# The last channel group of the up projection leaves PSUM through ScalarE, and GpSimd adds it to the up sum

**Profile.** How to read it: one execution, slowest core, us unless ns; L and a number is a source line. 1 busy time by engine, 2 the same in 40 slices (tenths; PEclk the granted TensorE clock), 3 DMA queues, 4 the chain that set the end, 5 groups by cost and what they waited for, 6 DMA issues and landing times.

```text
span 1613.9 us, 21991 instructions
## 1 busy us (share of the span) xinstructions
PE 1496.3 (93%) x6674; PEld 1160.2 (72%) x6674; DVE 1245.3 (77%) x1998; ACT 859.7 (53%) x1452; POOL 748.7 (46%) x795
## 2 busy tenths in 40 slices
PE   6776489999999999999999999999999999999997
PEld 2333368888887888788877888887877777777785
DVE  2336577888878797988888797979888796978764
ACT  3452636555564746566554747565554545454543
POOL 3102235454644454554545454645545454546354
PEclk9988599999999999999999999999999999999999
DMA  7414111232313040322323140412222122112110
GB/s 197 137 59 138 62 60 46 78 105 72 112 59 118 21 136 35 107 83 72 111 66 118 38 139 18 144 37 97 87 72 86 53 73 66 66 55 70 46 53 27
DMA packets 79263, 129.87 MB, mean 80 GB/s; under 512 B 15772, under 2 KB 17692, under 8 KB 79144
## 3 DMA queue, kind: packets, MB, share of 16 engines
q1 hardware_dynamic: 79144, 128.45, 24.7%
HBM read 78.08 MB, written 50.34 MB: 80 GB/s over the span
## 4 chain that ended last, share of the span: by engine, by line
PE 69%; DVE 8%; issue 7%; POOL 2%; ACT 1%; POOLq 0%; DVEq 0%; ACTq 0%
PE y_ps L1311 8%; PE y_ps L1313 8%; PE y_ps L1312 8%; PE bank L1298 6%; PE gate_ps L1298 6%; PE up_ps L1298 6%; PE bank L1299 5%; PE gate_ps L1299 5%; PE up_ps L1299 5%; PE bank L1246 5%; PE bank L1251 2%; DVE gate_sum L1009 2%; DVE up_sum L1009 2%; PE bank L1269 2%; PE bank L1277 2%
## 5 line engine op out<-in xcount | busy, mean ns | idle before, releaser
L540 POOL TENSOR_TENSOR up_sum<-up_sum,gate_sum 128x512 f32<-128x512 f32 x176 | 288.6, 1640 | 336.8 <-ACT gate_sum L712 332.6
L547 POOL TENSOR_TENSOR h<-up_sum,h 128x512 fp32r<-128x512 f32 x176 | 229.3, 1303 | 144.0 <-ACT h L718 144.0
L1311 PE MATMUL y_ps<-dn_w,h 128*128 128x512 f32 x704 | 277.0, 393 | 3.1 <-POOL h L547 1.2
L1313 PE MATMUL y_ps<-dn_w,h 128*128 128x512 f32 x704 | 276.1, 392 | 0.0
L1312 PE MATMUL y_ps<-dn_w,h 128*128 128x512 f32 x704 | 275.7, 392 | 0.0
L712 ACT ACTIVATE gate_sum<-gate_sum 128x512 f32<-128x512 f32 x176 | 111.3, 633 | 296.2 <-DVE gate_sum L1009 294.9
L1298 PE MATMUL up_ps<-ffn_x,gu_w 128*128 128x512 f32 x469 | 192.4, 410 | 5.7 <-DVE gate_sum L1009 5.1
L1298 PE MATMUL gate_ps<-ffn_x,gu_w 128*128 128x512 f32 x470 | 192.4, 409 | 5.5 <-DVE gate_sum L1009 4.4
L1298 PE MATMUL bank<-ffn_x,gu_w 128*128 128x512 f32 x469 | 192.1, 410 | 4.8 <-DVE gate_sum L1009 4.1
L718 ACT ACTIVATE h<-up_sum 128x512 fp32r<-128x512 f32 x176 | 111.5, 633 | 159.1 <-POOL up_sum L540 158.8
L1009 DVE SCALAR_TENSOR_TENSOR gate_sum<-bank,gu_scale,gate_sum 128x512 f32<-128x512 f32 x176 | 131.4, 747 | 76.3 <-PE bank L1299 76.2
(11 more groups left out here) (135 smaller groups left out, 2755.3 us busy)
## 6 DMA issues: line engine op xcount, KB each, us to landing
rows<-in_L_attn_u_dram SPq DMA_DIRECT2D x64, 256.0 KB, 4.0
ug_scratch<-ugo SPq DMA_DIRECT2D x64, 256.0 KB, 2.4
chan_p<-ug_scratch SPq DMA_DIRECT2D x64, 256.0 KB, 3.0
xb<-in_L_attn_u_dram SPq DMA_DIRECT2D x64, 256.0 KB, 3.8
xnew_scratch<-xb SPq DMA_DIRECT2D x64, 256.0 KB, 2.0
xb<-xnew_scratch SPq DMA_DIRECT2D x32, 256.0 KB, 4.9
fin<-xnew_scratch SPq DMA_DIRECT2D x32, 256.0 KB, 5.2
out_dram<-xb SPq DMA_DIRECT2D x32, 256.0 KB, 2.0
```

Source lines behind the costliest of these rows:

```text
L540: nc.gpsimd.tensor_tensor(Tu[:, q % 2, :], Tu[:, q % 2, :], Tg[:, q % 2, :], ALU.mult).then_inc(S_["h_ok"], 1)
L547: nc.gpsimd.tensor_tensor(H2[:, q % 2, :], Tu[:, q % 2, :], H1[:, q % 2, :].bitcast(F32), ALU.subtract).then_inc(S_["h2_ok"], 1)
L1311: nc.tensor.matmul(yps[s][:, :], H1[:, q % 2, rows_], V1[:, i, :], start=(i == 0), stop=False)
L1313: nc.tensor.matmul(yps[s][:, :], H2[:, q % 2, rows_], V1[:, i, :], start=False, stop=(i == NCH - 1)).then_inc(S_["d_mm"], 1)
```

**Old kernel.**

- median of 3 runs: 1612.46 us (1612.12 to 1612.72)
- profiled execution: 1615.65 us, its span 1613.9 us
- TensorE matmul (PE), busy: 1496.3 us, 93%
- TensorE weight load (PEld): 1160.2 us, 72%
- VectorE (DVE): 1245.3 us, 77%
- ScalarE (ACT): 859.7 us, 53%
- GpSimd (POOL): 748.7 us, 46%

**Reference program.**

```python
h = _layernorm(x) * (1 + ca) + sa
x = x + ga * _L0_attn_ref(h, a, b, c, d, gate_w, gate_b, d_lr_u, d_lr_v)   # g = sigmoid(h @ gate_w.T + gate_b), scan
h = _layernorm(x) * (1 + cb) + sb
# _L0_ffn_ref, I = 1408, group size 128 along the 512 input channels:
w_gu = _dequant_fp4(gate_up_packed, gate_up_scales, 128)    # [2*1408, 512], one scale per row and group of 128
w_down = _dequant_fp4(down_packed, down_scales, 128)        # [512, 1408]
gate, up = split(h @ w_gu.T)
y = (silu(gate) * up) @ w_down.T
x = x + gb * y / sqrt(mean(y * y) + 1e-6)
```

**Modification.** The up product of k = 3 is no longer added by VectorE. ScalarE copies it, scaled, out of PSUM into a new buffer `up_last` (U3), just ahead of the silu of that chunk; GpSimd adds the buffer to `up_sum`, and then multiplies as before. VectorE's count of sums per chunk falls from 6 to 5, and TensorE waits for the new copy before it reuses that bank. The buffer is single, so a copy waits for the addition of the chunk before.

```diff
-        sb("gap", [P, 704], F32)
+        U3 = sb("up_last", [P, TOK], F32)
+        sb("gap", [P, 192], F32)
...
         def by_dve(q, kind, k):
-            return 6 * q + 2 * (k - 1) + kind + 1
+            return 5 * q + 2 * (k - 1) + kind + 1
...
             def chunk_h(q):
+                pool.wait_ge(S_["u3_ok"], q + 1)
+                pool.wait_ge(S_["ev_v"], by_dve(q, 1, DC - 2))
+                nc.gpsimd.tensor_tensor(Tu[:, q % 2, :], Tu[:, q % 2, :], U3[:, :], ALU.add).then_inc(S_["u3_used"], 1)
                 pool.wait_ge(S_["silu_ok"], q + 1)
-                pool.wait_ge(S_["ev_v"], by_dve(q, 1, DC - 1))
+                pool.wait_ge(S_["u3_used"], q + 1)
                 nc.gpsimd.tensor_tensor(Tu[:, q % 2, :], Tu[:, q % 2, :], Tg[:, q % 2, :],
                                         ALU.mult).then_inc(S_["h_ok"], 1)
...
+            def last_part(q):
+                act.wait_ge(S_["grp_mm"], group(q, 1, DC - 1) + 1)
+                if q:
+                    act.wait_ge(S_["u3_used"], q)
+                nc.scalar.activation(U3[:, :], turn[group(q, 1, DC - 1) % 3][:, :], ACT.Copy,
+                                     scale=gsc[:, NCH + q % NCH, DC - 1:DC]).then_inc(S_["u3_ok"], 1)
...
                     if q:
+                        last_part(q - 1)
                         chunk_silu(q - 1)
...
+            last_part(NQ - 1)
             chunk_silu(NQ - 1)
...
             def add_parts(q, k):
-                for kind in (0, 1):
+                for kind in ((0, 1) if k < DC - 1 else (0,)):
...
                         if k_ == 0:
                             pe.wait_ge(S_["ev_a"], by_act(q_, kind_))
+                        elif k_ == DC - 1 and kind_:
+                            pe.wait_ge(S_["u3_ok"], q_ + 1)
                         else:
                             pe.wait_ge(S_["ev_v"], by_dve(q_, kind_, k_))
```

More of the change, by code:

```diff
@@ L161, in adaln_block_kernel @@
             p_first p_scan carry_ok p_mul yT_ok yT_mm x_new p_stat p_mv p_chain p_rstd p_norm hT2_mm modP_ok x_next
-            x1_ok x2_ok grp_mm ev_a ev_v silu_ok h_ok h1_ok h2_ok d_mm
+            x1_ok x2_ok grp_mm ev_a ev_v u3_ok u3_used silu_ok h_ok h1_ok h2_ok d_mm
             sq_ok rms_a rms_ok y_used out_ok gb_in
```

**Estimate beforehand.** TensorE was taken to bound the chunk loop, with only its waits for VectorE recoverable. From 1612.5 us, 12 us of gain and 3 us of cost gave 1603.5 us, range 1592 to 1614 us.

**Outcome.** Run time went up by 2.4%.

The changed kernel takes 1654.2 us (median of 4 runs, 1651.81 to 1655.9) against 1612.59 us for the kernel before in the same comparison: a ratio of 1.0244, 95% interval 1.0223 to 1.0265. It is 2.4% slower, 42 us. The profiled execution took 1655.9 us, its span 1653.8 us.

What follows compares the result with a forecast made beforehand.

Steps and rivals of the forecast that it cites:

- TensorE is nearly full in ordinary tiles: Chunk loop, tiles before the last four: TensorE has hardly any idle time, 86.85 us busy of 87.
- the gain lies in its waits for VectorE: First chunks of a tile: weight loads wait 41.4 us for VectorE to empty a bank, about 25 us truly lost.
- The gain, put at 12 us: Taking 0.74 us off each of three or four crowded chunks wins back about half of the 25 us.
- The copy: Scaled copy added to ScalarE, about 0.63 us; it moves ScalarE's splits back, within about 3 us against the gain.
- GpSimd's later row scales: Last tiles: GpSimd reaches the row scales later, where VectorE already waits; within about 3 us against the gain.
- the bank of the last up group would come free about 0.5 us earlier: Each chunk's last up group: its bank was said to be free about 0.5 us earlier.
- GpSimd was said to have room: Late tile: GpSimd about 44 us busy of 87, so one more addition of 1.3 to 1.64 us fits.
- the later product: GpSimd's product comes 0.8 to 1.2 us later; down waits until two chunks later, slack 2 us, so mostly no cost.
- The other side: Chunks with row scales and output additions: GpSimd falls behind, about 1 us net per tile, 1628 us; chance of slower 0.16.

**Why the prediction was wrong.**

The prediction was 1603.5 us, range 1592 to 1614; the kernel took 1654.2 us.

**The main cause.** GpSimd's addition of the copied group ahead of the product costs 58 us, as TensorE then waits longer for all three other engines. The changed kernel with that addition alone left out took 1596.0 us, against 1654.2 us with it. The full account: VectorE's relief gives at most 27 us (with the last group's sum, copy and addition all left out the kernel took 1588.66 us, the kernel before 1615.56 us in the same comparison); ScalarE's copy takes 7 back (1588.66 to 1596.0 us); the addition takes 58. Together +38 us, against a ratio of 1.0244, some 40 us.

What TensorE's weight loads waited for from 210 us on, in us, adds up to these differences:

| waits for | before | changed | without the addition | without sum, copy and addition |
|---|---|---|---|---|
| VectorE's sums, to empty a bank | 41.4 | 54.1 | 34.7 | 32.0 |
| VectorE's end of the scan, ahead of transposes | 14.5 | 8.2 | 1.2 | 1.2 |
| VectorE's splits for the gate | 0 | 3.6 | 0 | 0 |
| ScalarE's first copies | 3.6 | 27.8 | 13.7 | 3.6 |
| ScalarE's norms | 6.5 | 7.6 | 4.6 | 4.7 |
| GpSimd's rest (H2), ahead of the down product | 1.6 | 12.6 | 1.8 | 1.6 |

Other waits hardly differ. The addition is the difference between "changed" and "without the addition", 58 us: 30 for VectorE, 17 for ScalarE, 11 for GpSimd itself.

**That TensorE is nearly full in ordinary tiles, and that the gain lies in its waits for VectorE: right.** An ordinary tile gained 0.2 us of 87.8 by the relief, a tile with a change of batch 3.7, one of the last tiles 5.1.

**The gain, put at 12 us: too small by half.** About 25 us of waits for VectorE were taken as lost and half of them as recoverable; the relief was worth up to 27 us. Emptying banks gave 9.4 us of it; the transposes, 13.3 us, weren't counted. And in an ordinary tile the waits for a bank aren't in its first chunks but in the fourth and the eleventh, 1.3 us in all.

**The copy: too cheap.** It was put at about 3 us together with GpSimd's later row scales; it cost 7 us alone. That the bank of the last up group would come free about 0.5 us earlier didn't hold where ScalarE is held up: at the end of the sixth chunk of a tile its matmuls end at 805.79 us and the copy begins at 806.53 us, behind two norms.

**The step that failed: GpSimd was said to have room, and the later product mostly to cost nothing, so that only some 3 us stood against the gain.** Room was read from the busy share, 44 us of 87, and the slack was looked for at one consumer, the down product. Even there it wasn't enough: TensorE waits 12.6 us ahead of the down products for GpSimd's rest, 1.8 us with the addition left out. Three other paths have little or no slack in the places shown, and all were in the kernel before:

- ScalarE works in order. Its rounding of the product stands ahead of norms, silu and the first copies that give TensorE its banks. It already waited 158.8 us for the product before; that wait is 270.7 us now and 94.8 us with the addition left out. In the sixth chunk of an ordinary tile the way from the row statistics to ScalarE's first copy is 7.95 us instead of 6.33, and the chunk takes 8.27 instead of 7.31 us; with the addition left out the way is 6.98 us, and the chunk takes 7.31 us.
- GpSimd's queue holds the row scales and the output additions behind the product. In the last tiles VectorE waits 1.63 us for the scales, 0.17 us without the addition, and those tiles are 6.9 us longer for the addition (78.74 to 85.64 us). With two output additions cut short the change costs 1.8% and not 2.4% (1.0146 over 0.9968).
- VectorE and GpSimd hold each other up when both read two inputs from SBUF. At the start of a tile the addition begins 0.24 us before VectorE's splits, which take 6.30 us in place of 3.18; the first chunk grows by 0.9 us. With the addition held until silu is done the first chunk is back at 10.09 us and the run takes 1646.27 us, 8 less, though an ordinary tile gains only 0.2 us, as its last chunk grows.

The Trainium skill states the last point in the page "SBUF — State Buffer", section "Who interferes with whom": a VectorE operation with two SBUF inputs and a GpSimd operation that reads SBUF exclude each other, and the issue order decides which one waits. The trace agrees that they hold each other up: 4.01 us for GpSimd's product where VectorE began first, 3.92 us for VectorE's three splits (1.89 before) where GpSimd did. It agrees on the order only in part. In the kernel before, the product also waited for four splits that began after it. With a zero buffer added in the kernel before, an addition that began 0.22 us behind the first split went ahead of the others in eight tiles and behind all of them in three. There the measurement decides.

**The other side** was seen and mis-sized. The prediction named GpSimd falling behind at the row scales and output additions as the strongest way to a slower kernel, at 1628 us, and gave a slower outcome 0.16. That path is real, but it priced one of several and left out ScalarE's queue behind the product, which lengthens the sixth chunk in each of the first twelve tiles.

Where the 58 us lie: 15 in the eight ordinary tiles (88.44 to 90.29 us), 18 in the three with a change of batch (89.43 to 95.34), 21 in the thirteenth to fifteenth (78.74 to 85.64), so mostly in the tiles that VectorE's relief had shortened; the rest is outside these tiles. What isn't settled is the split by mechanism. The table gives the engine that TensorE waited for last, not what had held that engine up, and VectorE's part holds both the collision and its waits for the row scales. Two output additions cut short gave back about 11 us of the change's loss; no run removed the collision, or the longer way through ScalarE's queue, by itself.

**What to carry to other kernels.**

Before work goes to an engine with a low busy share, look at who waits for that engine's results and what stands behind that wait in its own queue: here GpSimd was 46% busy, but ScalarE stood 159 us waiting for its product, with TensorE's bank releases behind. A wait of an engine that works in order has to be priced by what comes after it in its program, not by that engine's load. And an operation that becomes ready earlier than its predecessor did can hold up a neighbour that used to come first, as the addition did with VectorE's splits.

**What the runs showed of the hardware that was not expected.**

- Which of the two engines is stretched by a collision didn't follow from who began first. With VectorE's splits begun first (739.15 us) GpSimd's product (739.38) ended only after all of them, 4.01 us in place of 1.3. With the addition of a zero buffer in the kernel before, 0.22 us behind the first split in every tile, that happened in three tiles of eleven; in the other eight the addition took 1.6 us and VectorE's five splits 6.4 us in place of 3.1. With the changed kernel's addition left out, the product began 0.91 us behind the first split, took 1.53 us, and held one split for 1 us.
- One GpSimd addition of 128x512 (1.3 to 1.4 us busy, 244 us in all) moved the run by 58 us in the changed kernel, and by 81 us in the kernel before, where nothing was taken from VectorE in exchange.
